# Reordering ScalarE's first work in a fused conditional mix and FFN: both halves' mix blocks ahead of the first weight tile's cast

## The diff under test

ScalarE's order of work at the start is changed; no operation is added or left out, and no other engine's program is touched. Before, its order behind the first half's odd blocks was: first weight tile's cast, odd blocks of the second half, eight y casts, second weight tile's cast. Now it is: odd blocks of the second half, four y casts, first weight tile's cast, four y casts, second weight tile's cast.

```diff
             act.wait_ge(diag_zeroed, 1)
             odd_blocks(0)
+            odd_blocks(1)
+            for g in range(HG):
+                y_group(g)
             early_high(0)
-            odd_blocks(1)
-            for g in range(GROUPS):
+            for g in range(HG, GROUPS):
                 y_group(g)
             early_high(1)
             early_signs(0)
```

## The program it belongs to

```python
W = L0_cond_weights[itok_B_0_15]                 # (32, 32, 32)
y = jnp.einsum('bct,bcd->bdt', x, W)

def _binary_diff_weight(w, base):
    d = w - base
    return base + jnp.mean(jnp.abs(d)) * jnp.sign(d)

W1, W2, W3 = ...                                 # each from (w, mean_w)
gate = jnp.einsum('bsh,ih->bsi', y, W1)          # 512 -> 1792
up = jnp.einsum('bsh,ih->bsi', y, W3)
h = jax.nn.silu(gate) * up
return x + jnp.einsum('bsi,hi->bsh', h, W2)
```

## The kernel as it stood

| what | value |
|---|---|
| time, median of 3 | 259.62 us (259.61 to 259.92) |
| profiled execution | 260.14 us, its span 258.1 us |
| TensorE matmuls (PE) busy | 251.8 us, 98% |
| VectorE (DVE) busy | 156.5 us, 61% |
| ScalarE (ACT) busy | 97.5 us, 38% |
| chain of work that ended last | PE 95%, DVE 2%, DMA 1%, issue 1% |
| granted TensorE clock | full (1.00) in all slices |
| DMA from 8.9 to 18.1 us | 409 to 417 GB/s |
| last partial sums of w1 - m1 done | VectorE 30.58 us, ScalarE 31.75 us |

### One profiled run, no edit

How to read it: one execution, slowest core, us unless ns; L and a number is a source line. 1 busy time by engine, 2 the same in 40 slices (tenths; PEclk the granted TensorE clock), 3 DMA queues, 4 the chain that set the end, 5 groups by cost and what they waited for, 6 DMA issues and landing times.

```text
span 258.1 us, 3778 instructions
## 1 busy us (share of the span) xinstructions
PE 251.8 (98%) x1162; PEld 210.4 (81%) x1162; DVE 156.5 (61%) x250; ACT 97.5 (38%) x175; POOL 1.2 (0%) x5
## 2 busy tenths in 40 slices
PE   8979999999999999999999999999999999999995
PEld 8878888888888888888888888888888888888883
DVE  4869657575455564777667776587744345543373
ACT  5096925646544546222122121123322343222400
POOL 1000000000000000000000000000000000000000
PEclk9999999999999999999999999999999999999999
DMA  5999434342422233222233222363000000000035
GB/s 181 408 411 403 153 114 141 110 159 84 150 91 81 81 121 125 81 81 81 85 120 120 81 81 81 100 234 154 3 0 0 0 0 0 0 0 0 0 120 209
DMA packets 14200, 28.69 MB, mean 111 GB/s; under 512 B 1520, under 2 KB 2032, under 8 KB 14192
## 3 DMA queue, kind: packets, MB, share of 16 engines
q1 hardware_dynamic: 14192, 28.58, 32.3%
HBM read 26.48 MB, written 2.10 MB: 111 GB/s over the span
## 4 chain that ended last, share of the span: by engine, by line
PE 95%; DVE 2%; DMA 1%; issue 1%; ACT 0%; SPq 0%; DVEq 0%
PE bank L264 18%; PE bank L266 18%; PE bank L265 18%; PE bank L306 10%; PE bank L308 10%; PE bank L307 10%; PE bank L234 3%; PE bank L279 1%; PE bank L296 1%; PE bank L297 1%; PE bank L280 1%; PE bank L281 1%; DVE base L630 1%; DMA base<-in_cond_w 1%; ACT base L442 0%
## 5 line engine op out<-in xcount | busy, mean ns | idle before, releaser
L264 PE MATMUL bank<-y_high,w_high 128*128 128x512 f32 x208 | 81.3, 391 | 0.0
L265 PE MATMUL bank<-y_low,w_high 128*128 128x512 f32 x208 | 81.0, 390 | 0.0
L266 PE MATMUL bank<-y_high,w_low 128*128 128x512 f32 x208 | 81.0, 389 | 0.0
L583 DVE TENSOR_TENSOR w_low<-base,w_high 128x512 fp32r<-128x512 f32 x41 | 28.3, 690 | 56.1 <-ACT w_high L411 56.1
L411 ACT CAST w_high<-base 128x512 fp32r (+1 forms) x39 | 24.2, 620 | 76.9 <-PE bank L308 44.3
L264 PEld LDWEIGHTS bank<-y_high,w_high 128*128 128x128 f32 x208 | 39.1, 188 | 8.2 <-DVE w_low L664 0.2
L266 PEld LDWEIGHTS bank<-y_high,w_low 128*128 128x128 f32 x208 | 39.1, 188 | 8.1
L265 PEld LDWEIGHTS bank<-y_low,w_high 128*128 128x128 f32 x208 | 39.1, 188 | 8.0
L307 PE MATMUL bank<-w_low,h_high 128*128 128x512 f32 x112 | 43.6, 389 | 0.0
L306 PE MATMUL bank<-w_high,h_high 128*128 128x512 f32 x112 | 43.6, 389 | 0.0
L308 PE MATMUL bank<-w_high,h_low 128*128 128x512 f32 x112 | 43.6, 389 | 0.0
(11 more groups left out here) (50 smaller groups left out, 144.5 us busy)
## 6 DMA issues: line engine op xcount, KB each, us to landing
base<-in_m SPq DMA_DIRECT2D x29, 256.0 KB, 2.8
stage<-in_w SPq DMA_DIRECT2D x28, 256.0 KB, 2.7
base<-in_m SPq DMA_DIRECT2D x6, 512.0 KB, 12.4
hidden<-in_w SPq DMA_DIRECT2D x6, 512.0 KB, 13.7
hidden<-in_x SPq DMA_DIRECT2D x2, 1024.0 KB, 7.2
base<-in_x SPq DMA_DIRECT2D x1, 2048.0 KB, 9.2
out<-base SPq DMA_DIRECT2D x8, 256.0 KB, 2.6
base<-in_cond_w SPq DMA_DIRECT2D x1, 256.0 KB, 2.8
```

The source lines that it names most:

```text
L264: nc.tensor.matmul(dst, w_high[:, s, n], y_high[:, k, t], start=(k == 0), stop=False)
L265: nc.tensor.matmul(dst, w_high[:, s, n], y_low[:, k, t], start=False, stop=False)
L266: last = nc.tensor.matmul(dst, w_low[:, s, n], y_high[:, k, t], start=False, stop=(k == KT - 1))
L583: nc.vector.tensor_tensor(w_low[:, s, :], tile_of(base[mat[phase]], u), w_high[:, s, :].bitcast(F32), ALU.subtract)\
```

## Measured

Faster: a run takes 0.54% less time than it did.

| what | before | changed |
|---|---|---|
| time, median of 5 (same chip) | 259.87 us (259.61 to 260.19) | 258.30 us (257.88 to 259.01) |
| ratio, 95% interval | | 0.9946 (0.9925 to 0.9968) |
| profiled execution | 260.14 us, span 258.1 us | 259.01 us, span 257.0 us |
| TensorE matmuls busy | 251.8 us | 252.8 us |

The kernel is faster by 0.54%, or 1.4 us by the ratio; the interval reaches from 0.8 to 1.95 us. The five times of the changed kernel lie over 1.1 us, 257.88, 258.18, 258.30, 258.87 and 259.01, where those of before lie over 0.6 us. The profiled execution is the slowest of the five.

The account below looks back on a forecast made before the run. TensorE, busy 98% of the span, was taken to bound the kernel; closing its one long gap gives 259.62 - 1.68 = 257.94 us. Predicted 257.95 us, range 257.6 to 258.6 us, with chance 0.93 for faster by over 0.2%.

Parts of the forecast that it names:

- The timetable of ScalarE and VectorE: At the start: odd blocks done at 12.25 us, weight cast about 14.95, first weight low part 16.0, other four 18.3.
- The whole sequence behind has no gap, so it shifts as one: Behind the matmul adding the partial sums, 34.54 us before and 32.86 then, TensorE's whole sequence shifts by 1.68 us.
- The size of the saving: Second half's mixing follows at 12.73 us without a gap, ending near 16.54 instead of 18.22 us: 1.68 us earlier.
- The feared slowdown: TensorE, without rest from 8.9 us, gets half its clock for some 4 us: costs 2 us and more, ending near 260.3.

## Looking back

### Why the prediction was right, and which term of it was mis-sized

The forecast was 257.95 us, from 259.62 less one gap of 1.68 us. The five timed executions gave a median of 258.30 us against 259.87, and a repeat of the same kernel 257.92 against 259.82. Direction and mechanism held. That the first median came within 0.4 us of the forecast is in part luck: the prediction left out two terms that work in opposite directions, a start that costs 0.24 us and a warm-up that can end 1.5 us later.

**The main cause.** TensorE bounds the kernel, and before the change it stood still for 1.68 us because ScalarE wrote the second half's odd mix blocks only after a weight cast that waited until 13.05 us for its load. Moving the blocks ahead closes the gap, provided that the first tile's operands are ready by then. Both halves of the edit were tried alone. With the odd blocks alone moved ahead the kernel took 259.22 us, 0.70 less than before, as the y casts were then held by the same load and the first tile started at 17.24 us. With the y casts alone moved ahead it took 261.99 us, 2.07 more. Together they give 1.4 to 1.9 us. Earlier low parts on VectorE are worth nothing by themselves; they matter once the gap is closed.

**The timetable of ScalarE and VectorE: right.** Forecast and measured: odd blocks done at 12.25 and 12.08 us, weight cast done at 14.95 and 14.90 us, first weight low part at 16.0 and 15.81 us, the last y low part at 18.3 and 18.55 us. None is met by a waiting TensorE.

**"The whole sequence behind has no gap, so it shifts as one": right.** From the end of mixing to the end of the span it is 239.8 or 239.9 us, in the kernel before and in the changed one alike. VectorE's waits for w1's loads grew to 0.78 and 1.33 us, but it had 3.00 us in hand before the coefficient.

**The size of the saving: the step that missed.** The prediction took the start of mixing as fixed at 8.92 us and each half as 3.81 us. Neither holds.
- The two halves back to back take 7.38 us and not 2 x 3.81 = 7.62 us. Each start after a wait costs some 0.24 us, and one of the two is gone. In the repeat, where mixing started at 8.79 us, the end of mixing moved from 18.22 to 16.18 us: 1.68 for the gap, 0.24 for that, and 0.13 for the earlier start, 2.04 us in all but for rounding, with a span of 256.0 us against 258.1.
- In the first profile the warm-up matmuls ended only at 10.06 us, since their passes came twice as fast only from about 7 us on and not from about 4. Mixing started 1.14 us later than before, and the end of mixing moved by 1.01 us: -1.68 - 0.47 + 1.14, where 0.47 is 7.62 less the 7.15 us that 64 passes take straight behind the warm-up. The span was 257.0 us.

So the same kernel gains about 1 or about 2 us, by when TensorE gets up to pace, and the forecast of 1.68 lay between. The kernel before hid such a delay in its gap. The test was to lengthen the warm-up by 16 passes, 1.8 us of work: the old order went from 259.92 to 260.23 us, the new one from 257.92 or 258.30 to 259.49 us. The 257.92 us comes from four like executions on another chip than the 259.49 us. How often the slower start comes, and whether the chip decides it, stays open. That the faster and the slower ones among the five untouched timings differ for this reason is shown for the slowest one by its profile, and only inferred for the others.

**The feared slowdown: the wrong way round.** The prediction named as its strongest danger that TensorE, with no rest left, would be granted half its clock. In the changed kernel the granted clock stayed at 1.00 over all of the mixing. It did fall where a rest became longer: with the y casts alone moved ahead, TensorE idled 2.00 us, and about 1 us after it resumed the granted clock went to 0.50 for some 3 us, which cost 1.63 us. That the longer rest is the cause is not shown: one of that kernel's four executions had no such fall.

### What to carry to other kernels

When an in-order engine feeds a fully busy one, look at what stands in its queue behind an instruction that waits for a load: work that could have been done 2.15 us earlier (here two small copies of 0.61 us together, at 13.70 us instead of 11.55) may be what the busy engine lacks. Closing a gap is worth its length only if the next operands are ready as well and nothing ahead of the gap varies; compute the new critical chain back to the start of the kernel, and be ready for a wider spread, as the gap may have hidden something: here the changed kernel's times lay over 1.1 us in one set of runs and over 0.2 us in another. Before lengthening an idle stretch of TensorE in a trial, remember that the granted clock may fall after it, so that the trial measures more than the wait.

### What the runs showed of the hardware

**The moment at which TensorE gets faster after its start moves by 3 us between executions.** The warm-up passes, 26 matmuls of two passes each, started every 0.21 us until about 4 us in the profile before and until about 7 us in the changed kernel's first one, then every 0.11 us. 13 passes began at the slower pace in the one and 29 in the other. The slower pace is that of the mixing passes where the granted clock is 0.50, the 1.2 GHz level: these start every 0.215 us, against 0.111 us at 1.00, the 2.4 GHz level. The 1.00 that the views print for the first microseconds is not a reading: the trace's list of granted clocks has its first entry, 1.00, at 3.97 us in the profile before and at 7.23 us in the changed kernel's first one, just where the passes get faster, and the views take time without an entry as full clock. The Trainium skill, "TensorE: Matmul & The Clock Gate", section "Part 1: The HAM clock gate (the "warmup" mystery)", says that the number of slow matmuls at a kernel's start is run-variable, with 6, 11 or 14 in one kernel, and puts the spread of the moment at plus or minus 500 ns; these profiles agree that both vary, but their moments lie further apart, over some 3 us.

**The granted clock fell after a rest of 2.00 us and not after one of 1.68 us.** With 1.68 us ahead of the second half's mixing, 14.41 to 18.22 us stayed at 1.00 in the profile before. With 2.00 us, where the y casts alone were moved ahead, it fell to 0.50 from about 15.7 to 19.1 us; three of that kernel's four executions show a mean clock of 0.993, and the fourth 1.000 with 261.04 us. A rest of 1.45 us ahead of all mixing, with 20 warm-up matmuls, was followed by no fall. Two neighbouring lengths in single profiles are no threshold.
